# One block for a graph kernel's preparation and first pass, which gathers rows in the edges' own order and sums over pairs of an edge group and a node tile

## The edit

The two blocks of the preparation and the block of the first pass become one block, `prepare_gin`. The source list is loaded first, turned into columns by TensorE and ScalarE, and 48 of the gathers (12 groups of 4) are issued from it before the 13 gathers of edge fields; 80 more follow those. The ring has 32 groups of 512 edges. The rest of the gathers, 1564 in all instead of 1664, take their indices through a small transfer for each group. The sums go over 488 pairs of a group and a node tile, by three lists that are made in the preparation: four one-hot matrices, four matmuls that accumulate in one bank, and one add for each pair. The columns that later stages need are computed after 64 pairs. The diff is cut to its core.

```diff
+HIST_FROM = 8
+HIST = (PAIRS // 8 - HIST_FROM) * 2
...
-def pair_rounds(eng, tick, behind):
+def pair_rounds(eng, tick, behind, nodes_from=None, between=None):
+    first = NODES_FROM if nodes_from is None else nodes_from
     for b in range(ROUND):
         tick(0, b, None)
-    with eng.Fori(1, NODES_FROM) as r:
+    with eng.Fori(1, first) as r:
         for b in range(ROUND):
             tick(r * ROUND, b, None)
+    if between is not None:
+        between()
     for b in range(ROUND):
-        tick(NODES_FROM * ROUND, b, NODES_FROM)
-    with eng.Fori(NODES_FROM + 1, PAIRS // ROUND) as r:
+        tick(first * ROUND, b, first)
+    with eng.Fori(first + 1, PAIRS // ROUND) as r:
         for b in range(ROUND):
             tick(r * ROUND, b, r)
     for b in range(behind):
         k = PAIRS // ROUND + b // ROUND
         tick(k * ROUND, b % ROUND, k)
...
+def deep_rounds(eng, tick, deep, ticks):
+    whole = (GROUPS_E - deep) // deep
+    for b in range(deep):
+        tick(0, b)
+    with eng.Fori(1, whole) as r:
+        for b in range(deep):
+            tick(r, b)
+    for n in range(whole * deep, ticks):
+        tick(n // deep, n % deep)
...
-def prepare(nc, s, A):
...
+def prepare_gin(nc, s, A):
...
+    DEEP = 32
+    EARLY = 12
+    ring_flat = wk.f32(DEEP * B4 * C1)
+    ring = ring_flat.rearrange("p (r t f) -> p r t f", r=DEEP, t=B4)
+    slots = wk.i32(DEEP * B4).rearrange("p (r t) -> p r t", r=DEEP)
+    onehot = wk.f32(2 * B4 * P).rearrange("p (r t n) -> p r t n", r=2, t=B4)
...
-            sp.wait_ge(raw_clean, 6)
-            load_edges(sp, raw_dst_v, A["dst"], 1)
-            load_edges(sp, raw_src_v, A["src"], 1)
-            load_edges(sp, rows_v[:, :, W, :], A["edge_weight"], 1)
-            load_edges(sp, raw_attr_v, A["edge_attr_4"].rearrange("e f -> (e f)"), 4)
+            sp.wait_ge(raw_clean, 1)
+            load_edges(sp, raw_src_v, A["src"], 1, src_loaded)
+            sp.wait_ge(raw_clean, 7)
+            load_edges(sp, raw_dst_v, A["dst"], 1, raw_loaded)
+            load_edges(sp, rows_v[:, :, W, :], A["edge_weight"], 1, raw_loaded)
+            load_edges(sp, raw_attr_v, A["edge_attr_4"].rearrange("e f -> (e f)"), 4, raw_loaded)
...
+            sp.wait_ge(rows_out, 16 * 6)
+            sp.wait_ge(arena_free, 1)
+            for k, to in enumerate((pair_tile, pair_node, pair_last)):
+                sp.dma_start(to, s.gin_lists[k:k + 1, :]).then_inc(lists_loaded, 16)
+            sp.dma_start(first_i, s.gin_lists[1].partition_broadcast(P)).then_inc(lists_loaded, 16)
+            sp.dma_start(tile_i, s.tile_list.partition_broadcast(P)).then_inc(tiles_spread, 16)
+            sp.wait_ge(lists_loaded, 16 * 4)
+            end, steps = sp.alloc_register("gin_last_of_group"), sp.alloc_register("gin_last_steps")
+            def tick(r, b):
+                base = r * DEEP
+                if live(base, b, 0, GROUPS_E):
+                    sp.wait_ge(landed[b], r * (16 * B4) + 16 * B4)
+                    sp.sem_inc(arrived, 1)
+                if live(base, b, 0, GROUPS_E - DEEP):
+                    sp.dma_start(slots[:, b, :], s.sources[:, bass.ds((base + (b + DEEP)) * B4, B4)]).then_inc(slots_landed[b], 16)
+                if live(base, b, 2, GROUPS_E - DEEP):
+                    sp.load([end], pair_last[0:1, bass.ds(base + (b - 2), 1)])
+                    sp.reg_alu(steps, end, 1, ALU.max)
+                    sp.wait_ge(part_ready, sp.snap(steps, min_val=1, max_val=PAIRS))
+                    sp.sem_inc(freed, 1)
+                if isinstance(base, int) and base + b == GROUPS_E // DEEP * DEEP - DEEP:
+                    sp.wait_ge(columns_ready, 1)
+                    for n, t in enumerate((s.weight_col, bucket_col, src_col, dst_row_col)):
+                        sp.dma_start(s.saved_cols[:, n * STEPS:(n + 1) * STEPS], t).then_inc(saved, 16)
+            deep_rounds(sp, tick, DEEP, GROUPS_E)
...
+            for n in range(n_parts):
+                act.wait_ge(edges_turned, n + 1)
+                a, m = parts[n]
+                nc.scalar.copy(s.sources[:, a * P:(a + m) * P], quarter(n)).then_inc(edges_taken, 1)
+            for n in range(n_parts):
+                act.wait_ge(edges_turned, n_parts + n + 1)
+                a, m = parts[n]
+                nc.scalar.copy(targets0[:, a * P:(a + m) * P], quarter(n)).then_inc(edges_taken, 1)
...
+            def gather(b, at):
+                for i in range(B4):
+                    pool.indirect_dma_start(ring[:, b, i, 0:C], None, A["x"],
+                                            bass.IndirectOffsetOnAxis(ap=at(i), axis=0)).then_inc(landed[b], 16)
+            def gather_static(g):
+                pool.sem_inc(released, 1)
+                gather(g, lambda i: s.sources[:, g * B4 + i:g * B4 + i + 1])
+            pool.wait_ge(edges_taken, n_parts)
+            for g in range(EARLY):
+                gather_static(g)
+            pool.wait_ge(edges_taken, 2 * n_parts)
             pool.wait_ge(edge_stored, 16)
             pool.wait_ge(tiles_ready, 1)
             for c in range(CH):
                 pool.indirect_dma_start(rows[:, c * NF * P:(c + 1) * NF * P], None, s.edge_rows,
                                         bass.IndirectOffsetOnAxis(ap=edge_tile_i[:, c:c + 1], axis=0)).then_inc(by_step, 16)
+            for g in range(EARLY, DEEP):
+                gather_static(g)
+            def tick(r, b):
+                pool.wait_ge(slots_landed[b], r * 16 + 16)
+                pool.wait_ge(freed, r * DEEP + (b + 1))
+                pool.sem_inc(released, 1)
+                gather(b, lambda i: slots[:, b, i:i + 1])
+            deep_rounds(pool, tick, DEEP, GROUPS_E - DEEP)
...
+            pe.wait_ge(lists_loaded, 16 * 4)
+            at, tile, group, slot = (pe.alloc_register("gin_ring_" + n) for n in ("at", "tile", "group", "slot"))
+            def tick(base, b, k):
+                q = base + b
+                if live(base, b, 0, PAIRS):
+                    pe.load([at], pair_tile[0:1, bass.ds(q, 1)])
+                    pe.reg_alu(tile, at, 0, ALU.max)
+                    pe.reg_alu(group, tile, 2, ALU.logical_shift_right)
+                    pe.reg_alu(slot, tile, (DEEP - 1) * B4, ALU.bitwise_and)
+                    of = pe.snap(pe.snap(slot, min_val=0, max_val=(DEEP - 1) * B4) * C1)
+                    pe.wait_ge(arrived, pe.snap(group, min_val=0, max_val=GROUPS_E - 1) + 1)
+                    pe.wait_ge(onehot_ready, q + 1)
+                    wait(pe, added, q)
+                    for i in range(B4):
+                        m = nc.tensor.matmul(s.bank(PART + b % 2)[:, 0:C1], onehot[:, b % 2, i, :],
+                                             ring_flat[:, bass.ds(of + i * C1, C1)], start=i == 0, stop=i == B4 - 1)
+                    m.then_inc(part_ready, 1)
+            pair_rounds(pe, tick, 0)
...
+            v.memset(ring[:, :, :, C:C1], 1.0)
+            dve.wait_ge(src_loaded, 16 * 3)
+            v.tensor_copy(rows_v[:, :, SRC, :], raw_src_v).then_inc(src_ready, 1)
...
+            dve.wait_ge(groups_turned, 1)
+            done(v.tensor_copy(ends_row[:, 0:PAIRS_UP], s.psum[:, 0:PAIRS_UP]))
+            for c in range(G):
+                done(v.tensor_scalar(less[:, 0:PAIRS_UP], ends_row[:, 0:PAIRS_UP], tile_no[:, c:c + 1], 0.0, ALU.is_lt, ALU.add,
+                                     accum_out=group_of[:, c:c + 1]))
+            done(v.tensor_tensor(node_of, tile_no[:, 0:G], group_of, ALU.subtract))
+            v.tensor_scalar(lists_i[:, 0, :], group_of, float(B4), None, ALU.mult)
+            v.tensor_copy(lists_i[:, 1, :], node_of)
+            v.engine_nop().then_inc(lists_ready, 1)
+            dve.wait_ge(by_step, 16 * CH)
...
+            v.engine_nop().then_inc(arena_free, 1)
+            dve.wait_ge(rows_out, 16 * 6)
+            dve.wait_ge(edges_taken, 2 * n_parts)
+            v.tensor_copy(targets, targets0)
             v.memset(s.hist[:, :], 0.0).then_inc(counted, 1)
...
-            def tick(base, b):
-                if live(base, b, 0):
-                    wait(dve, part_ready, base + (b - 7))
-                    v.tensor_copy(slots[:, b, :], s.feature_row[:, steps4(base, b)]).then_inc(rows_ready, 1)
-                lag = 6
-                if live(base, b, lag):
-                    wait(dve, part_ready, base + (b - lag - 1))
+            def tick(base, b, k):
+                q = base + b
+                if live(base, b, 0, PAIRS):
+                    dve.load([tile], pair_tile[0:1, bass.ds(q, 1)])
+                    n = dve.snap(tile, min_val=0, max_val=(GROUPS_E - 1) * B4)
+                    wait(dve, part_ready, base + (b - 1))
                     for i in range(B4):
-                        at = bass.ds((base + (b - lag)) * B4 + i, 1)
-                        m = v.tensor_scalar(onehot[:, b % 2, i], s.iota_row[:, :], s.rel_col[:, at], None, ALU.is_equal)
```

(204 more changed lines are left out.)

101 lines of the change are left out of this document (16 added, 85 removed).

## What the kernel has to compute

```python
neigh = jax.ops.segment_sum(feat[edge_src], edge_dst, num_segments=N_NODES)
h = (1.0 + eps[0]) * feat + neigh
h = jnp.maximum(h @ W1 + b1, 0.0) @ W2 + b2
...
x = _layernorm(x + _L0_gnn_ref(x, src, dst, ...), axis=-1)   # first pass
x = _layernorm(x + _L1_gnn_ref(x, edge_attr_4, ...), axis=-1)
x = _layernorm(x + _L2_gnn_ref(x, edge_index, edge_weight, ...), axis=-1)
x = _layernorm(x + _L3_gnn_ref(x, edge_weight, ..., src, dst), axis=-1)
```

## The kernel as it stood

| what | value |
|---|---|
| time, median of 3 runs | 9879.16 us (9874.76 to 9885.47) |
| the profiled execution: own time, span | 9879.33 us, 9877.6 us |
| GpSimd busy | 6310.5 us (64%), 6578 instructions |
| TensorE busy (matmul) | 5830.3 us (59%) |
| VectorE busy | 5572.7 us (56%) |
| ScalarE busy | 1783.1 us (18%) |
| gathers of the first pass (L397, from `x`) | 1664, 949 ns each, 1579.0 us |
| gathers of the last pass (L1607) | 1564, 948 ns each, 1482.5 us |

### One profiled run, no edit

One profiled execution on the slowest core, in us unless ns is written; L12 is line 12 of the kernel. 1 busy time (PEld: TensorE's weight loads), 2 busy tenths in 40 slices (PEclk: granted clock), 3 DMA queues, 4 the chain that ended last, 5 costly groups with the idle time before them and its releaser, 6 DMA issues. The chain is left out here.

```text
span 9877.6 us, 164776 instructions
## 1 busy us (share of the span) xinstructions
PE 5830.3 (59%) x30088; PEld 4943.5 (50%) x30089; DVE 5572.7 (56%) x18226; ACT 1783.1 (18%) x6622; POOL 6310.5 (64%) x6578
## 2 busy tenths in 40 slices
PE   2333333337899999998933333333288744444467
PEld 1333333334677777776933333333277644444455
DVE  5444444442677777777675555555488633333344
ACT  0000000002344444444410000000033200111011
POOL 3777777770577777776057777777600077777776
PEclk6555555555899999999955555555599655555555
DMA  4111111110222222222022222221144111111122
GB/s 143 26 26 26 26 26 26 26 26 17 49 53 53 53 53 53 53 53 60 14 49 53 53 52 53 52 53 53 45 117 117 51 27 27 27 27 27 27 32 33
DMA packets 517421, 454.93 MB, mean 46 GB/s; under 512 B 215141, under 2 KB 405398, under 8 KB 516724
## 3 DMA queue, kind: packets, MB, share of 16 engines
q0 software_dynamic: 211664, 227.12, 11.8%
q1 hardware_dynamic: 289567, 220.75, 9.3%
q10 hardware_dynamic: 16132, 6.40, 0.3%
HBM read 366.50 MB, written 86.41 MB: 46 GB/s over the span
## 5 line engine op out<-in xcount | busy, mean ns | idle before, releaser
L1607 POOL DMA_INDIRECT work<-x_saved,work x1564 | 1482.5, 948 | 1238.5 <-DMA work<-arena 762.2
L1389 POOL DMA_INDIRECT scattered<-work x1664 | 1632.1, 981 | 844.7 <-issue 505.9
L397 POOL DMA_INDIRECT work<-message_table,work x1664 | 1603.4, 964 | 823.2 <-issue 505.9
L397 POOL DMA_INDIRECT work<-in_x_dram,work x1664 | 1579.0, 949 | 554.8 <-issue 398.3
L1418 PE MATMUL psum<-X,work 128*128 x3328 | 817.4, 424 | 1330.6 <-DVE work L1456 1281.8
L457 PE MATMUL psum<-work 128*128 128x65 f32 x3328 | 817.3, 424 | 1284.5 <-DMA work<-in_x_dram,work 1128.6
L1651 PE MATMUL psum<-work 128*128 x3904 | 939.8, 426 | 979.4 <-SPq L1626 904.1
L1418 PEld LDWEIGHTS psum<-X,work 128*128 128x128 f32 x3328 | 740.9, 328 | 1407.2 <-issue 1407.2
L457 PEld LDWEIGHTS psum<-work 128*128 128x128 f32 x3328 | 740.8, 328 | 1361.0 <-issue 1323.4
L1651 PEld LDWEIGHTS psum<-work 128*128 128x128 f32 x3904 | 864.0, 328 | 1059.3 <-issue 1056.1
L1722 DVE TENSOR_SCALAR work<-work,arena 128x128 f32<-128x128 f32 x1952 | 550.9, 358 | 1107.9 <-PE psum L1651 967.9
(11 more groups left out here) (289 smaller groups left out, 8642.8 us busy)
## 6 DMA issues: line engine op xcount, KB each, us to landing
work<-scattered SPq DMA_DIRECT2D x488, 136.0 KB, 2.1
work<-reset_rows SPq DMA_DIRECT2D x416, 128.0 KB, 3.1
work<-rel_rows SPq DMA_DIRECT2D x416, 128.0 KB, 3.2
work<-in_x_dram,work POOLq DMA_INDIRECT x1664, 2.4
work<-message_table,work POOLq DMA_INDIRECT x1664, 2.5
scattered<-work POOLq DMA_INDIRECT x1664, 2.2
work<-x_saved,work POOLq DMA_INDIRECT x1564
edge_rows<-arena SPq DMA_DIRECT2D x1, 7488.0 KB
```

The costliest lines, as they stand in the source:

```text
L397: pool.indirect_dma_start(ring_rows(b % RING, i), None, table, bass.IndirectOffsetOnAxis(ap=slots[:, b, i:i + 1], axis=0)).then_inc(landed ...
L1389: pool.indirect_dma_start(s.scattered, bass.IndirectOffsetOnAxis(ap=at, axis=0), rows[:, b, i, :], None).then_inc(sent[b], 16)
L1607: pool.indirect_dma_start(ring[:, b, i, :], None, table, bass.IndirectOffsetOnAxis(ap=slots[:, b, i:i + 1], axis=0)).then_inc(landed[b], 16)
```

## Timing with the edit

The kernel now needs 2.3% less time.

| | before | changed |
|---|---|---|
| time, median of 4 runs each | 9878.42 us (9874.76 to 9885.47) | 9656.22 us (9648.47 to 9664.74) |
| span of the profiled execution | 9877.6 us | 9656.8 us |

The ratio is 0.9774, with a 95% interval of 0.9757 to 0.9791: faster by 222 us. The forecast was 9675 us.

What follows compares the result with a forecast made beforehand. GpSimd's gather stream bounds the pass: early gathers until 95 us, 13 field gathers to 111 us, 1516 gathers to 2001 us, dense stretches and tail to 2030 us. That is 205 us earlier, giving 9675 us, range 9635 to 9730 us.

Steps and rivals of the forecast that it cites:

- GpSimd's gathers set the pace of the pass: First pass: GpSimd issues 401 gathers in 500 us, one every 1.247 us, and the pairs should keep up.
- 100 gathers less are worth 125 us: First pass: the change removes 100 gathers, which saves 125 us.
- The gathers start near 15 us: Start of the preparation: first gather estimated at 15 us, after the source list's loads, cast, transposes and copies; before, 142.57 us.
- The 48 early gathers are slowed by VectorE's dense work and end near 95 us: Preparation: 60 us undisturbed, but slowed beside dense VectorE work (34 gathers in 50 us instead of 40), ending near 95 us.
- Two dense stretches cost 9 us each, and the last group's tail 10 us: Merged block: turning and computing the columns cost about 9 us each; the last group's landing, pair and add some 10 us.
- What follows is unchanged: Code after the first pass: its time stays the same, so the pass's gain of 205 us carries through.
- The pairs might set the pace instead: First pass, rival: 488 serial pairs at 4.5 us from 165 us end at 2361 us; 10005 us total; slower had chance 0.03.

## Looking back

### Why the prediction was right, and which term of it was mis-sized

The main cause of the 222 us is that the pass is a stream of indirect gathers on GpSimd, one every 1.247 us, and the change both shortens the stream and starts it earlier. Held until the preparation was over, the stream of 1564 gathers ended at 2116.23 us, 118 us ahead of the kernel before with its 1664 gathers; released at 13.02 us it ended at 2005.14 us, another 111 us ahead. The mean step from gather to gather was 1.254 us in the kernel before and 1.257 us in the held one, so the first half is read as the 100 gathers less; they were not taken away alone.

- *GpSimd's gathers set the pace of the pass.* Right. The rate, 401 gathers in 500 us, is the same before and after, though the work of TensorE and VectorE beside it changed. With 397.5 us of accumulating instructions added to VectorE during the pass, the rate stayed and the time was 0.9766 of before against 0.9774 without them.
- *100 gathers less are worth 125 us.* Right, as far as the runs show it: with the start of the gathers held at the end of the preparation, the pass took 121 us less from its first gather to its end.
- *The gathers start near 15 us.* Right: 13.02 us, and the early ones hardly delay the preparation. With them moved behind the field gathers, the field gathers started at 76.44 us against 76.57 us, and the pass ended 60.5 us later, where 48 x 1.247 us are 59.9 us.
- *The 48 early gathers are slowed by VectorE's dense work and end near 95 us.* This is the term that was mis-sized. They ended at 74.4 us, at an undisturbed pace but for two of them (1.93 and 1.56 us instead of 0.94 us), and the field gathers waited for the preparation, until 76.57 us. The last field gather was followed at 92.72 us, not 111 us, which is 18 us of the 25 us by which the pass ended ahead of the forecast (2005 against 2030 us). The prediction had read "VectorE dense" as the cause of the loss in one stretch of the trace before, 34 gathers in 50 us instead of 40, and carried it to another stretch with other instructions. What counts is the kind: 212 two-input float32 instructions of 1.89 us, added during the pass, cost 197.7 us, 0.93 us each, while 212 accumulating one-input instructions of 1.88 us cost nothing: the pass ended at 2005.23 us. 210 of the two-input ones each held one gather that began while they ran; it ended only 0.80 to 0.83 us after the instruction. It is not the accumulator that spares a gather: beside a cast of 1.89 us and strided copies of 3.09 us, with one input and no accumulator, gathers kept 0.94 us. The stretch that was read consists of two-input instructions (1.89 us) and fast one-input ones (1.02 us), and gathers were slowed beside both:

```profile
152.23 1.02 DVE L474 TENSOR_SCALAR arena<-work 128x1664 int32<-128x1664 int32 x1
152.60 1.70 POOL L397 DMA_INDIRECT work<-in_x_dram,work  x1 [0.30 <-issue]
...
158.08 1.89 DVE L480 SCALAR_TENSOR_TENSOR message_row<-arena 128x1664 int32<-128x1664 f32 x1
158.47 2.32 POOL L397 DMA_INDIRECT work<-in_x_dram,work  x1 [0.30 <-issue]
```

In the changed kernel the preparation consists mostly of accumulating comparisons (thirteen of 1.95 us) and strided copies, and only two of its instructions beside the early gathers, both two-input ones, slowed one. That the time still fell into the range is owed to the shortness of that stretch, 48 gathers, and not to the reading. The Trainium skill, SBUF — State Buffer, section Who interferes with whom, has this line: "A DVE instruction with at most one SBUF input, outside the 2-port perf modes, does not contend with GpSimd". The trace agrees: gathers kept 0.94 us beside such instructions, the accumulating ones of 1.95 us and the strided copies. The same section of the Trainium skill also names tensor_scalar without an accumulator among those that can contend. Here too the trace agrees: a gather beside one of 1.03 us took 1.70 us.

- *Two dense stretches cost 9 us each, and the last group's tail 10 us.* Together they were too high by 6 us: 28 us were added to the 1516 gathers at 1.247 us, and from 92.72 us to the end of the pass 22 us more than these were needed. Computing the columns cost 7.7 us (11 gathers in 21.45 us, 13.7 us at the usual pace), near the forecast. Turning them, with its inputs in PSUM, cost far less than 9 us: the gather beside its one two-input subtraction took 2.10 us, 1.2 us more than usual, and one beside a memset of 5.47 us and a tensor_scalar of 0.36 us behind it took 2.57 us, 1.6 us more. From the last gather's issue to the end of the pass 6.3 us went by. Some 5 us of the rest are spread thinly over the stream, whose usual step is nearer 1.25 us.
- *What follows is unchanged.* Nearly. The next block's first load came 7.5 us after the end of the pass, where it had come 3.0 us after it, so 4.5 us were given back at the block's end; what in it takes this time was not tried. The other 4 us by which the profiled span gained less than the pass lie in later code that the change left alone, and that part differed by up to 19 us between the six profiles here, so nothing is read from it.
- *The pairs might set the pace instead.* They don't: TensorE was busy 240 us in 500 us of the pass, and VectorE had room for 397.5 us more. The 4.5 us for a pair, from which this rival was priced, is in no row. While gathers lay ready for the pairs, from 154.31 to 212.31 us, VectorE began a pair's one-hots every 1.93 us, and 3.2 gathers for each pair take 4.0 us.

### What to carry to other kernels

Where one engine's stream of instructions sets a pass, count its instructions and look for the idle time in front of it: each one left out, and each one moved into idle time, is worth its full issue interval, here 1.247 us. A preparation that looks busy can still hide such a stream, if what it runs doesn't hinder that engine. To price a disturbance, look at which instruction stands beside each slowed one, not at how busy the other engine is in the stretch.

### What the runs showed of the hardware

An indirect gather on GpSimd is slowed by VectorE according to the kind of VectorE's instruction: 0.93 us on average were lost to each float32 tensor_tensor of 1.89 us with both inputs in SBUF, none to an equally long tensor_scalar with an accumulator or to a strided copy of 3.09 us. The loss is a wait: 210 gathers that began while such a tensor_tensor ran ended 0.80 to 0.83 us after it, while an undisturbed gather takes 0.94 us in all. Open is a gather of 2.57 us that began late in a memset of 5.47 us and ended 0.81 us after the tensor_scalar of 0.36 us behind it; three gathers earlier in the same memset took 0.94 to 0.95 us. The DMA engines' load, 86% between 15 and 60 us, left the pace of the gathers as it was.
